# Attention with one exponential in fp32 and native fp32 value matmuls of head pairs, in place of split P and split V

## The edit

P stays in fp32: one exponential for each block, no rounding, no low part. V is one fp32 copy with 32 columns of the head and 32 columns of ones. The value product is a native fp32 matmul with 64 columns of weights; the two heads of a pair write to partitions 0 to 63 and 64 to 127 of one PSUM bank, one matmul behind the other. A pair's four blocks are spread over two slots, at `kb` 0 and 2 of each. P lies in a ring of four heads. V is copied by POOL, and the gathering of heads, the division and the projection come some blocks later than before.

```diff
-    VW = 3 * HD
-    DVE_LO = (3,)
+    VW = 2 * HD
+    RING = 4
+    NP = H // 2
...
-        v_sb = [sb(f"v_{i}", [P, KB, HALF * VW + P - VW], F32R) for i in range(2)]
+        v_sb = [sb(f"v_{i}", [P, KB, HALF, VW]) for i in range(2)]
-        p_full = sb("p_full", [P, KB, S])
-        p_hi = sb("p_hi", [P, KB, S], F32R)
-        p_lo = sb("p_lo", [P, KB, S], F32R)
-        staged = sb("staged", [VW, 2, S])
-        o_by_hi = sb("o_by_hi", [P, S])
-        o_by_lo = sb("o_by_lo", [P, S])
+        p_t = sb("p_t", [P, RING, KB, S])
+        staged = sb("staged", [P, 2, S])
+        o_un = sb("o_un", [P, 2, S])
...
 # PE
-                    if head_exists(b, h - 3):
-                        ...
-                        wait_lo(pe, y, kb)
-                        v_head = v_sb[half][:, kb, hv * VW:hv * VW + P]
-                        pe.matmul(pv_ps[:, hy % 2, :], v_head, p_hi[:, kb, :], start=(kb == 0), stop=False)
-                        last = pe.matmul(pv_ps[:, hy % 2, :], v_head, p_lo[:, kb, :], start=False, stop=(kb == KB - 1))
-                        last.then_inc(p_used, 1)
+                    if kb % 2 == 0 and head_exists(b, h - 4 - h % 2):
+                        weigh_values(b, h - 4 - h % 2, 2 * (h % 2) + kb // 2)
...
+            def weigh_values(b, h, kb):
...
+                    at_least(pe, o_staged, i - 1)
+                pe.wait_ge(exp_done, KB * (H * b + h + 1) + kb + 1)
+                for head in range(2):
+                    last = pe.matmul(pv_ps[VW * head:VW * head + VW, even // 2 % 2, :], v_sb[half][:, kb, hv + head, :],
+                                     p_t[:, (even + head) % RING, kb, :], start=(kb == 0), stop=(kb == KB - 1))
+                last.then_inc(p_used, 1)
...
 # ACT
-                        act.activation(p_full[:, kb, :], st_ps[:, kb % 2, :], ACT.Exp, scale=SCALE)
-                        act.activation(p_hi[:, kb, :], st_ps[:, kb % 2, :], ACT.Exp, scale=SCALE).then_inc(exp_done, 1)
+                        act.activation(p_t[:, (h - 2) % RING, kb, :], st_ps[:, kb % 2, :], ACT.Exp, scale=SCALE).then_inc(exp_done, 1)
...
-                if head_exists(b, h - 3):
+                if h % 2 == 1 and head_exists(b, h - 5):
...
-                    act.activation(staged[:, (h - 3) % 2, :], pv_ps[0:VW, (h - 3) % 2, :], ACT.Copy).then_inc(o_staged, 1)
+                    act.activation(staged[:, parity, :], pv_ps[:, parity, :], ACT.Copy).then_inc(o_staged, 1)
...
 # POOL
-                            pool.tensor_tensor(o_t[:], o_by_hi[:], o_by_lo[:], ALU.add).then_inc(o_summed, 1)
-                    if head_exists(b, h - 2) and kb not in DVE_LO:
-                        make_lo(pool, H * b + h - 2, kb)
+                    if kb == 0 and h in (1, 5) and not tail:
...
+                        pool.tensor_copy(v_sb[i][:, :, :, 0:HD], v_in[:].rearrange("p k (h c) -> p k h c", c=HD)).then_inc(v_ready, 1)
...
 # DVE
-                        dve.tensor_tensor(v_part(i, 1), v_in[:].rearrange("p k (h c) -> p k h c", c=HD), f32(v_part(i, 0)), ALU.subtract).then_inc(v_lo_ready, 1)
-                    if (kb - 1) % KB in DVE_LO and head_exists(b, h - 2 - (kb == 0)):
-                        make_lo(dve, H * b + h - 2 - (kb == 0), (kb - 1) % KB)
```

More of the change, by code:

```diff
@@ L427, in attend_and_route @@
         exp_done = sem("exp_done")
-        p_lo_dve = sem("p_lo_dve")
-        p_lo_pool = sem("p_lo_pool")
         p_used = sem("p_used")
+        v_taken = sem("v_taken")
         group_begun = sem("group_begun")
         o_staged = sem("o_staged")
-        o_summed = sem("o_summed")
         recip_done = sem("recip_done")
@@ L466, in attend_and_route @@
         v_loaded = sem("v_loaded")
-        v_hi_ready = sem("v_hi_ready")
-        v_lo_ready = sem("v_lo_ready")
+        v_ready = sem("v_ready")
         stacked = [sem(f"stacked_{i}") for i in range(2)]
@@ L487, in past_first @@
             return not isinstance(b, int) or b >= 2
[L489 to L504, removed]
         def group_exists(b, n):
             return not isinstance(b, int) or 0 <= NG * b + n < NG * B
[L511 to L516, removed]
+        PROJECT_AT = [divmod(31 + 4 * t + g, KB) for t in range(TT) for g in range(NG)]
+        RESIDUAL_AT = [divmod(35 + 4 * t, KB) for t in range(TT)]
+        MOMENTS_AT, *NORM_AT = [divmod(48 + n, KB) for n in range(3)]
+        TURN_AT = [divmod(51 + k, KB) for k in range(KT)]
+        X2T_AT = [divmod(51 + k, KB) for k in range(KT)]
+        LOGITS_AT = [divmod(55 + k, KB) for k in range(KT)]
         TAKE_LOGITS_AT, TURN_LOGITS_AT, SCORES_AT, EXP_AT, MASK_AT = [divmod(59 + n, KB) for n in range(5)]
@@ L571, in slot @@
                     sp.dma_start(x_res[:], x[c].rearrange("(t p) d -> p t d", p=P)).then_inc(x_res_loaded, 16)
-                def stack_head():
-                    z, j = u - 4, (h - 4) % GH
+                if h % 2 == 0 and head_exists(b, h - 6):
+                    i, j, n = NP * b + (h - 6) // 2, 2 * ((h - 6) // 2 % 2), (h - 6) // GH
                     if j == 0:
-                        at_least(sp, o_summed, NG * b + h // GH - 1)
+                        at_least(sp, o_norm_ready, NG * b + n - 1)
                         sp.sem_inc(group_begun, 1)
[L579 to L586, removed]
+                    sp.wait_ge(o_staged, i + 1)
+                    parity, buf = (h // 2 + 1) % 2, n % 2
+                    for part, dst in ((0, o_un), (1, sums)):
+                        for head in range(2):
+                            rows_to = slice(HD * (j + head), HD * (j + head) + HD)
+                            rows_from = slice(VW * head + HD * part, VW * head + HD * part + HD)
+                            sp.dma_start(dst[rows_to, buf, :], staged[rows_from, parity, :]).then_inc(stacked[parity], 16)
                 if not first and not tail and h in (0, 2):
@@ L594, in slot @@
                 if not tail and h == 3:
-                    sp.wait_ge(v_lo_ready, 2 * b + 1)
+                    sp.wait_ge(v_ready, 2 * b + 1)
                     load_v(b, 1)
@@ L601, in slot @@
                 if h == 11 and not tail and prefetch:
-                    sp.wait_ge(v_lo_ready, 2 * b + 2)
+                    sp.wait_ge(v_ready, 2 * b + 2)
                     load_v(b + 1, 0)
@@ L638, in slot @@
                 c = b - 1
-                G = NG * b + h // GH - 2
                 for kb in range(KB):
[L641 to L646, removed]
-                            pool.tensor_tensor(o_t[:], o_by_hi[:], o_by_lo[:], ALU.add).then_inc(o_summed, 1)
[L648 to L655, removed]
-                    if head_exists(b, h - 2) and kb not in DVE_LO:
-                        make_lo(pool, H * b + h - 2, kb)
@@ new lines, in slot @@
+                    if kb == 0 and h in (1, 5) and not tail:
+                        i = h // 4
+                        pool.wait_ge(v_loaded, 16 * (2 * b + i + 1))
+                        at_least(pool, p_used, KB * (NP * b - NP // 2 * (1 - i)))
+                        pool.sem_inc(v_taken, 1)
+                        pool.tensor_copy(v_sb[i][:, :, :, 0:HD], v_in[:].rearrange("p k (h c) -> p k h c", c=HD)).then_inc(v_ready, 1)
+                    if h % GH == 2 and kb == 3 and group_exists(b, (h - 10) // GH):
+                        G, buf = NG * b + (h - 10) // GH, (h - 10) // GH % 2
+                        pool.wait_ge(recip_done, KB * (G + 1))
+                        pool.wait_ge(stacked[0], 64 * (G + 1))
+                        pool.wait_ge(stacked[1], 64 * (G + 1))
+                        at_least(pool, ot_lo_ready, G)
+                        pool.tensor_tensor(o_t[:], o_un[:, buf, :], recip[:], ALU.mult).then_inc(o_norm_ready, 1)
@@ L658, in slot @@
+                    if h % GH == 0 and kb == 0 and group_exists(b, (h - 12) // GH):
+                        G, g = NG * b + (h - 12) // GH, (h - 12) // GH % NG
+                        pool.wait_ge(ot_hi_ready, G + 1)
+                        pool.tensor_tensor(ot_lo[:, g, :], o_t[:], f32(ot_hi[:, g, :]), ALU.subtract).then_inc(ot_lo_ready, 1)
                     if (h, kb) == MOMENTS_AT and not first:
@@ L690, in slot @@
                         act.wait_ge(st_done, KB * w + kb + 1)
-                        act.activation(p_full[:, kb, :], st_ps[:, kb % 2, :], ACT.Exp, scale=SCALE)
-                        act.activation(p_hi[:, kb, :], st_ps[:, kb % 2, :], ACT.Exp, scale=SCALE).then_inc(exp_done, 1)
[L694 to L704, removed]
+                        act.activation(p_t[:, (h - 2) % RING, kb, :], st_ps[:, kb % 2, :], ACT.Exp, scale=SCALE).then_inc(exp_done, 1)
+                    if kb == 3 and h % GH == 3 and group_exists(b, (h - 11) // GH):
+                        n = (h - 11) // GH
+                        g = n % NG
+                        act.wait_ge(o_norm_ready, NG * b + n + 1)
                         at_least(act, o_projected, TT * (b - 1) if g >= 2 else TT * b)
@@ L711, in slot @@
```

(42 more changed lines are left out.)

## What the kernel has to compute

```python
# attention, as in the reference (fp32 throughout)
scores = jnp.einsum('bhqd,bhkd->bhqk', Q, K) / np.sqrt(D_K)
attn = jax.nn.softmax(scores, axis=-1)
ctx = jnp.einsum('bhqk,bhkd->bhqd', attn, V)
x = x + jnp.tanh(g_xattn[0]) * (ctx @ w_o.T + b_o)
# then, on the layer norm of x: softmax gate, top 2 of 8 experts, SwiGLU of each
x = x + jnp.tanh(g_ffn[0]) * ffn(layernorm(x))
```

## Baseline

| | before |
|---|---|
| median of 3 executions | 5151.46 us (5150.95 to 5154.23) |
| span of the profiled execution | 5148.3 us |
| PE, share of the span | 89% |
| DVE | 54% |
| ACT | 41% |
| POOL | 34% |
| matmuls | 25610 |

### One profiled run, no edit

How to read it: one execution, slowest core, us unless ns; L and a number is a source line. 1 busy time by engine, 2 the same in 40 slices (tenths; PEclk the granted TensorE clock), 3 DMA queues, 4 the chain that set the end, 5 groups by cost and what they waited for, 6 DMA issues and landing times. The chain is left out here.

```text
span 5148.3 us, 78092 instructions
## 1 busy us (share of the span) xinstructions
PE 4579.8 (89%) x25610; PEld 3787.7 (74%) x25611; DVE 2782.6 (54%) x4666; ACT 2098.6 (41%) x4112; POOL 1769.8 (34%) x1342
## 2 busy tenths in 40 slices
PE   8999788777777777777767999999999999999999
PEld 7878555555555555555536999999999999999998
DVE  5455498888888888888853232232323223232322
ACT  2222186666666666666632232232323223232322
POOL 0000187666666666666642010020201001020100
PEclk9999898888888888888878999999999999999999
DMA  6666643333333333333314121121311212121111
GB/s 202 214 197 210 185 118 113 115 115 115 115 114 115 115 115 115 115 115 114 97 64 139 33 78 33 33 80 31 86 33 50 61 37 75 35 82 31 30 33 29
DMA packets 277419, 487.14 MB, mean 95 GB/s; under 512 B 52807, under 2 KB 69575, under 8 KB 277320
## 3 DMA queue, kind: packets, MB, share of 16 engines
q1 hardware_dynamic: 234280, 365.08, 24.4%
q0 software_dynamic: 43040, 121.13, 8.9%
HBM read 259.45 MB, written 176.29 MB: 85 GB/s over the span
## 5 line engine op out<-in xcount | busy, mean ns | idle before, releaser
L1339 PE MATMUL up_ps<-xt_hi,up_hi 128*128 128x256 f32 x4416 | 1237.6, 280 | 5.5 <-DVE up_lo L1281 5.5
L1341 PE MATMUL up_ps<-xt_lo,up_hi 128*128 128x256 f32 x4416 | 1233.5, 279 | 0.0
L1340 PE MATMUL up_ps<-xt_hi,up_lo 128*128 128x256 f32 x4416 | 1233.1, 279 | 0.0
L499 POOL TENSOR_TENSOR p_lo<-p_full,p_hi 128x512 fp32r<-128x512 f32 x768 | 997.9, 1312 | 574.6 <-ACT p_hi L693 572.2
L692 ACT ACTIVATE p_full<-st_ps 128x512 f32<-128x512 f32 x1024 | 620.1, 606 | 718.1 <-PE st_ps L950 714.4
L1179 POOL DMA_INDIRECT out_dram<-y,id_u x138 | 214.2, 1553 | 2029.4 <-DVE y L1290 1990.6
L928 PE MATMUL smax_ps<-kst,qst 96*128 96x512 f32 x1024 | 514.9, 504 | 367.8 <-DVE m_cols L760 364.3
L1300 DVE TENSOR_TENSOR h_raw<-gated_half,up_ps 128x256 f32<-128x256 f32 x552 | 232.4, 421 | 1122.6 <-ACT gated_half L1240 1122.4
L1339 PEld LDWEIGHTS up_ps<-xt_hi,up_hi 128*128 128x128 f32 x4416 | 829.9, 188 | 9.1 <-issue 5.9
L1341 PEld LDWEIGHTS up_ps<-xt_lo,up_hi 128*128 128x128 f32 x4416 | 831.2, 188 | 0.0
L1340 PEld LDWEIGHTS up_ps<-xt_hi,up_lo 128*128 128x128 f32 x4416 | 827.2, 187 | 3.2
(11 more groups left out here) (179 smaller groups left out, 7105.8 us busy)
## 6 DMA issues: line engine op xcount, KB each, us to landing
xg<-rows SPq DMA_DIRECT2D x70, 512.0 KB, 4.0
qst<-q_parts SPq DMA_DIRECT2D x128, 256.0 KB, 3.6
kst<-k_parts SPq DMA_DIRECT2D x128, 256.0 KB, 3.4
up_raw<-in_w_dram POOLq DMA_DIRECT2D x32, 1024.0 KB, 8.9
ctx_raw<-in_ctx_t_dram SPq DMA_DIRECT2D x16, 1024.0 KB, 6.7
x_tok<-in_x_dram SPq DMA_DIRECT2D x16, 1024.0 KB, 9.4
k_parts<-kst_hi SPq DMA_DIRECT2D x64, 256.0 KB, 6.2
k_parts<-kst_lo SPq DMA_DIRECT2D x64, 256.0 KB, 5.6
```

Source lines behind the costliest of these rows:

```text
L499: eng.tensor_tensor(p_lo[:, kb, :], p_full[:, kb, :], f32(p_hi[:, kb, :]), ALU.subtract).then_inc(p_lo_dve if kb in DVE_LO else p_lo_pool, 1)
L1339: pe.matmul(out, up_hi[:, w, k, cols], xt_hi[:, k, :], start=(k == 0), stop=False)
L1340: pe.matmul(out, up_lo[:, w, k, cols], xt_hi[:, k, :], start=False, stop=False)
L1341: last = pe.matmul(out, up_hi[:, w, k, cols], xt_lo[:, k, :], start=False, stop=(k == KT - 1))
```

## Measured

The edit saved 4.3% of the run time.

| | before | after |
|---|---|---|
| median | 5152.84 us (5150.95 to 5157.31, 4 executions) | 4935.28 us (4927.08 to 4946.65, 4 executions) |
| ratio, 95% interval | | 0.9574 (0.9558 to 0.9591) |
| span of the profiled execution | 5148.3 us | 4925.4 us |

The kernel became about 218 us faster. The first view is the groups by line of the kernel after, 1200 to 2200 us, which answers to the earlier trace rows: count | busy, mean ns | idle before, releaser.

What follows compares the result with a forecast made beforehand. No engine was full in attention; PE, working in order, waited for DVE and POOL. PE's 3.5 us plus 2.8 us for the value product made 6.3 us, with a tenth 6.9 us a head: 4860 us, range 4730 to 5080 us.

Steps and rivals of the forecast that it cites:

- The step of the prediction that took 1.1 us of DVE, 3.9 us of POOL and half of the exponentials off a head: Attention: a head loses 1.1 us of DVE, 3.9 us of POOL, half of ACT's exponentials; PE had waited for DVE and POOL.
- row on the maxima: Profile row for attention: 495 maxima in 1000 us, four a head, so one head takes about 8.08 us.
- the middle case: Value product on PE: second half of one head runs beside first half of the other; 2.8 us, PE needs 6.3 us.
- the first two cases: PE's need a head in attention: 5.4 us if a pair's heads overlap fully, 6.3 us if half.
- a tenth on top: Attention: a tenth added for stalls and clock, so a head takes 6.9 us, 1.15 us less than before.
- full overlap: Value product in attention: a pair's heads overlap fully, DVE and PE near 5.5 us, head about 6.5 us, kernel 4750 us.
- The way to the other side: Value product: tiles run one after the other, PE needs 7.3 us, head 8.5 us, kernel 5260 us; chance of slower 0.11.

## Afterwards

### Why the prediction came true, and which of its steps did not

**The outcome.** The time was forecast at 4860 us, in a range of 4730 to 5080 us. It came out at 4935 us, 218 us less than before, with a ratio of 0.9574 (0.9558 to 0.9591).

**The main cause.** The time came from work taken off the engines beside TensorE. With DVE's subtractions, POOL's subtractions and ACT's second exponential all put back, and their results used by nothing, the changed kernel took 5242 us, 306 us more, and was slower than the kernel before. One at a time, POOL's subtractions were worth 164 us, DVE's 56 us and the second exponential 53 us. TensorE (PE) had stood idle for 1.84 us a head in the stretch from 1200 to 2200 us, and after the change for 0.95 us, nearly always until DVE ended something. These 0.89 us are the gain of 0.81 us a head: the value product became 0.33 us dearer where TensorE is full, and the remaining 0.25 us go, by this difference, with its granted clock, which rose from 0.85 to 0.92 in that stretch. The step of the prediction that took 1.1 us of DVE, 3.9 us of POOL and half of the exponentials off a head named the right things. For POOL's part, the largest, it had the wrong mechanism: it let TensorE wait for the low parts of P, and of the 228 us that TensorE stood idle in 1000 us before the change only 4.8 us ended with one made by POOL.

**How POOL slowed the kernel.** POOL had slack, but beside its subtractions some of DVE's operations took longer. The layer norm's first two scalings took 2.69 us before and 1.00 us after; with POOL's subtractions alone put back they took 2.73 us. DVE's subtractions of P took 1077 ns before and 681 ns without POOL's. The maxima, which DVE reads from PSUM, took 678 and 681 ns, and the reciprocals 948 ns, before and after. TensorE waits for DVE at the norm and at the routing mask, and these two slots grew by 4.0 and 2.6 us a sequence in that run. The Trainium skill, page "SBUF — State Buffer", section "SBUF: two separate sides", says that GpSimd and a DVE operation in a 2-port mode or with two SBUF inputs take turns at one shared pair of ports, and that whichever starts first holds it for its whole instruction while the other is blocked. The traces agree: the norm's scalings took 1046 ns on average with POOL's subtractions and 541 ns without, while maxima and reciprocals stayed as they were. Some 70 of the 164 us don't belong to the gain: with POOL loaded, TensorE waited 2.3 us a sequence for the projection's low part in the new order, and ran at its lower clock after that (matmuls 0.43 us apart in place of 0.23 us).

**A cause that the prediction did not have.** Before the change DVE stood still for 4.85 to 5.37 us at the start of each of 13 passes of the attention loop, put down to "issue". The change shortened DVE's loop body from 270 to 247 instructions, and the pause went. With DVE's subtractions put back at one column, 268 instructions, there was no pause (0.4 us) and the kernel took 4937 us; with 8 more, 276 instructions, the pause of 4.6 us was back, the packets of the instruction queue went from 17 to 82, and the kernel took 5002 us. By the ratios the pause is worth 69 us (the two times differ by 65 us), so about that much of what was gained hung on the length of a loop. It showed in the waits of the kernel before ("issue" 41.2 us in 1000 us, 8 pauses), in the very row on the maxima that the prediction rested on, and was read over.

**The value product.** The prediction priced it at 1.9, 2.8 or 3.8 us a head for full, half or no overlap of the two heads of a pair, and took the middle case because the two instructions of a head stand together in TensorE's order. That step was wrong. The four instructions of a pair run 1.01 us up to the next matmul, against 0.96 us for the two instructions of one fp32 matmul: they overlap almost fully, and start in twos, 0.01 us apart. Which head an instruction belongs to the trace doesn't tell, so whether that order was as assumed stays open. The matmuls ahead and behind take longer, though, 0.41 and 0.34 us to the next start in place of 0.23 us. In whole slots the product costs 2.2 us a head (the shortest slot, 4.40 us, less 1.86 us for its eight other matmuls and 0.34 us for the turn of the maxima), where it was 1.87 us before. TensorE's need at full clock fell between the first two cases, at 3.5 + 2.2 = 5.7 us. The product did not speed the kernel up; it made the slots that TensorE fills 0.33 us longer. The Trainium skill, page "TensorE: Matmul & The Clock Gate", section "Part 3: Packing small matmuls — row/col tiling", says that matmuls in different column tiles run at the same time, and gives 2.38 times the speed for three tiles of 32 columns. These runs show it for two fp32 tiles of 64 columns: a pair's block takes 1.1 us in tiles and 1.6 us at full width, about 1.5 times.

**Stalls and clock.** The prediction put a tenth on top of TensorE's need. A head took 7.27 us where 5.7 us were needed, 28% on top. Of these 1.57 us TensorE stood idle for 0.95 us, because the DVE chains of the norm, the mask and the projection still stand in its way; the other 0.6 us it was busy and slower, at a granted clock of 0.92. So two errors worked against each other: a need 0.6 us too high, and a surcharge 0.9 us too low. The sum was off by 0.3 us a head (a gain of 1.15 us forecast, 0.81 us measured). The range held because they cancelled, and that was luck: for full overlap, the case nearest to what happened, the prediction's own figure was 4750 us, 185 us too low.

**The way to the other side.** It was that the tiles don't overlap and the kernel takes 5260 us. With the product at full width, where nothing overlaps, it took 4997 us, but that run computes other values, and its experts took 69 us less, with 67 tiles in place of 69. In attention alone it took 134 us longer than the changed kernel, which with the same experts would be some 5070 us (an estimate from these two numbers), still less than before the change. So that price was about 190 us too high, since fp32 instructions at full width follow each other after 0.43 us and not after half of 0.96 us, slots in which TensorE waits hide part of it (131 us idle in 1000 us fell to 93 us), and the granted clock rose from 0.92 to 0.98.

**What stays open.** If the parts add up, what was taken away is worth 306 + 69 = 375 us, and the gain is 218 us, so the rest of the change costs about 157 us. The dearer value product accounts for at most 0.33 x 256 = 85 us of that. The other 70 us or more, of the new order and gathering, were not taken apart. Nor do the parts quite add up: put back alone they give 273 us, of which some 70 us are the wait for the projection's low part, and together 306 us without that wait. A part of the surplus is that DVE's subtractions take longer beside POOL's, 1018 ns in place of 681 ns; the rest stays open.

### What to carry to other kernels

Work on an engine with slack is not free if a neighbour shares its way to memory: look for the same instruction with two durations in one trace, and ask what ran beside the long ones. When one engine takes its work in order and waits for several others, price a change slot by slot: here the shortest slots grew, and the gain lay in the slots where TensorE was waiting. When a variant computes other values, compare the stage that was edited and not only the total: here the routing changed, and the experts hid half of what the edit cost. Idle time put down to "issue" at the same line of each loop pass is worth a count of that engine's loop body, as a few instructions more or less can switch it on or off.

### What the runs showed of the hardware

- DVE's pause of about 5 us a loop pass depends on the length of its loop body: absent with 247 and 268 instructions, there with 270 (4.9 to 5.4 us) and 276, each time with some 65 more packets on the instruction queue over 13 passes (85 and 82 against 16 and 17). What the boundary hangs on was not tried; the loops of 268, 270 and 276 start at the same place of DVE's program, so length and place of the end were not told apart.
- Two fp32 matmuls of 64 columns into the two halves of one PSUM bank overlap almost fully, one written behind the other in the kernel: their four instructions start in twos, 0.01 us apart, and take 1.01 us up to the next matmul, against 0.43 us for each at full width. The matmuls around them take 0.41 and 0.34 us to the next start in place of 0.23 us, so a pair's block costs 1.1 us in a whole slot.
- POOL's fp32 subtractions lengthen some DVE operations and not others: the norm's scalings 541 to 1046 ns and subtractions of 32x512 with two SBUF inputs 681 to 1018 ns, but maxima from PSUM (678 and 681 ns) and reciprocals (948 ns) not at all.
- More work for TensorE can raise its clock: 0.92 in the changed kernel, where it stood idle for 131 us of 1000, 0.98 with the value product made 0.5 us a block longer (93 us idle), 0.87 with POOL's load put back (158 us idle).
